# Two pair sums joined by an addition on GpSimd instead of an accumulating transfer, with a new order of the calls

## The chip, the cores and the metric

The kernel runs on the 8 cores of one Trainium2 chip. Each core takes 4 of the 32 images; nothing is exchanged between cores. The metric is the device time of the slowest core in microseconds (us). TensorE (PE) multiplies matrices, VectorE (DVE) and ScalarE (ACT) work on tiles, GpSimd (POOL) works on tiles and issues transfers of its own queue, and SyncE (SP) issues the loads and stores.

## The reference

Per image (256 channels, 64 x 64), in float32:

```python
edge = relu(bn(dwconv3x3(x, edge_w)))
avg = mean(x, axis=(2, 3))
att = sigmoid(relu(avg @ fc1_w.T) @ fc2_w.T)
fused = concatenate([x * att, edge], axis=1)
out = bn(einsum('bchw,oc->bohw', fused, fusion_w) + fusion_b)
out = dwconv3x3(out, deform_w)
out = bn(einsum('bchw,oc->bohw', out, balance_w) + balance_b)
return out * x
```

So: a depthwise 3x3 convolution, a 512-to-256 product, a second depthwise 3x3 convolution, a 256-to-256 product, and a product with x.

## The kernel before, in words

The 256 channels lie as two chunks (c = 0, 1) of 128 partitions. An image is cut into 4 strips of 16 rows, so a core has 16 strips, k = 0 to 15, and a tile of a strip is 128 x 1024. Each engine has its own list of calls, written out by hand: a head, `step(k)` for k = 2 to 14, and a tail. The engines meet only through semaphores. A step holds work of several strips at once:

- **First depthwise convolution of strip k + 1** (`acc1`, in PSUM). TensorE (`conv`, L315) does centre and one tap of chunk 0 with diagonal weights; ScalarE begins the sum of chunk 1 (`begin_acc1`, L555) and makes one or two products apart (`side1_out`, L581), which GpSimd joins and adds (`join_side1` L1009, `add_side1` L1022); VectorE adds the other six taps of each chunk (`conv1`, L832), the last of them into `edge`. `edge_out` (ScalarE, L566) applies norm and relu.
- **First product of strip k** (`w1` with u = 0 to 3, L384 and L398). Each `w1(k, u)` fills one of the two halves of `prod`, and `mix_out(k, u)` (ScalarE, L593) empties it into `mix`. `w1(k, 2)` waits for `mix_out(k, 0)`, `w1(k, 3)` for `mix_out(k, 1)`, and the second product `w2(k - 2, 0)` for `mix_out(k, 2)`.
- **Second depthwise convolution of strip k - 1** (`acc2`, one PSUM tile for both chunks in turn). ScalarE begins it (`begin_acc2`, L617); VectorE adds three taps (`conv2`, L860), the last into `y`. The other five taps are *side products*: ScalarE writes each into one of four tiles of `terms` (`side_out(k, n, c)`, L631). Of a strip and chunk, `sum_a` adds tiles 2 and 3 onto 0 and 1 in one accumulating transfer of 1 MB (L1032); `sum_c` adds tile 1 onto 0 (L1042); `sum_d` adds the fifth product (L1052); `finish_y` adds the sum to `y` (L1062). All four are calls of GpSimd.
- **Second product of strip k - 2** (`w2(k - 2, u)`, L442), then `times_x` (VectorE, L876), which multiplies by x and empties `prod`. `w2(k, 2)` waits for `times_x(k, 0)`, `w2(k, 3)` for `times_x(k, 1)`, and `w1(k + 1, 0)` for `times_x(k - 2, 2)`.

Once an image, `sum_x` (ScalarE, L544) sums each tile of x, TensorE multiplies the sums (`squeeze`, L332, which waits for all eight of them, and `excite`, L342), and ScalarE scales the weights (`attend`). In the head, `scale_row` (TensorE, L350) and `scale_w2` (VectorE, L807) scale the weights of the second product; `begin_acc2(0, 0)` waits for them. In the last strip TensorE does four taps of the second convolution too (`conv2` of TensorE, L366).

A wait on GpSimd blocks all that stands behind it there, the issue of transfers too. A matmul call in fp32 is two instructions of the trace.

Of the kernel before, what the change touches and what calls it, by code (L numbers as in the profile page):

```python
# [12 lines left out]
LAST = TOTAL - 1  # L13
# [69 lines left out]
def build(nc: bass.Bass, x, params, w1_t, w2_t, fc1_t, fc2_t, out):  # L83
# [3 lines left out]
    with ExitStack() as ctx:  # L87
# [207 lines left out]
        def _(pe):  # L295
# [194 lines left out]
            conv(3, 0, 0, 1)  # L490
            w1(1, 3)
# [38 lines left out]
        def _(act):  # L530
# [129 lines left out]
            def step(k):  # L660
                side_out(k - 1, 3, 0)
                sum_middle(k + 3, 0)
                mix_out(k, 0)
                begin_acc2(k - 1, 0)
                side1_out(k + 1, 0, 0)
                begin_acc1(k + 2, 0)
                side_out(k - 1, 0, 1)
                mix_out(k, 1)
                side_out(k - 1, 1, 1)
                side_out(k - 1, 2, 1)  # L670
                side_out(k - 1, 3, 1)
                sum_middle(k + 3, 1)
# [4 lines left out]
                side_out(k - 1, 4, 0)
                side1_out(k + 1, 1, 1)
                begin_acc2(k - 1, 1)
# [45 lines left out]
            side_out(0, 1, 1)
            side_out(0, 2, 1)
# [30 lines left out]
            side_out(LAST, 1, 1)
            side_out(LAST, 1, 0)

        @block.vector  # L760
        def _(dve):
# [118 lines left out]
            def step(k):  # L880
                conv1(k + 1, 1, 0, 1)
                conv1(k + 1, 0, 0, 1)
                conv1(k + 1, 1, 1, 2)
                conv1(k + 1, 0, 1, 2)
                conv1(k + 1, 0, 2, 3)
                conv1(k + 1, 1, 2, 3)
                conv1(k + 1, 0, 3, 4)
                conv1(k + 1, 1, 3, 4)
                conv1(k + 1, 0, 4, 5)
                conv2(k - 1, 0, 0, 1)  # L890
                conv1(k + 1, 0, 5, 6)
# [3 lines left out]
                conv2(k - 1, 0, 1, 2)
                conv2(k - 1, 0, 2, 3)
                times_x(k - 2, 0)
                conv1(k + 1, 1, 5, 6)
                times_x(k - 2, 1)
                conv2(k - 1, 1, 0, 1)  # L900
                times_x(k - 2, 2)
                conv2(k - 1, 1, 1, 2)
                conv2(k - 1, 1, 2, 3)
                conv2(k - 1, 1, 3, 4)
                conv2(k - 1, 1, 4, 5)
                conv2(k - 1, 1, 5, 6)
                conv2(k - 1, 0, 3, 4)
                conv2(k - 1, 0, 4, 5)
                conv2(k - 1, 0, 5, 6)
                conv2(k - 1, 1, 6, 7)  # L910
# [80 lines left out]
        def _(pool):  # L991
# [74 lines left out]
            def step(k):  # L1066
# [75 lines left out]
```

## Time and profile before

| | us |
|---|---|
| median of 3 runs | 437.89 (437.75 to 438.03) |
| the profiled execution | 437.66 |
| its span on the slowest core (core 1) | 435.9 |
| spans of the 8 cores | 434.9 to 435.9 |
| PE busy | 418.5 |
| DVE busy | 394.1 |
| ACT busy | 376.1 |
| POOL busy | 295.3 |

The span runs from the first to the last instruction of a core; the remaining 1.8 us of the profiled execution lie around it. The granted clock of TensorE was 0.999 to 1.000 on every core. Busy times are of instructions alone; where two instructions of an engine overlap, the time counts once. Columns of a timeline row are: start, duration, engine, line, operation, output and inputs, count, and in brackets the idle time before it with what ended it.

### The profile page before, as it was taken

The numbers are of one execution on the slowest core, as the hardware profiler recorded it, in microseconds if no ns is written. First come the engines' busy times: TensorE is split into PE (matmuls) and PEld (weight loads), VectorE is DVE, ScalarE is ACT, GpSimd is POOL, SyncE is SP. The second block draws the span as 40 slices with busy tenths as digits, with TensorE's granted clock in tenths as the row PEclk, the third lists the DMA queues.
The fourth block names the chain that finished last, engine by engine and source line by source line (L and its number), as shares of the span: only waits on it lengthen the run. The fifth ranks groups of instructions, "written<-read, shape, count | busy, mean of one in ns | idle before, by whom it ended". The sixth has DMA issues, their size and how long they took to land.

```text
span 435.9 us, 3750 instructions; the slowest of 8 cores (434.9 to 435.9 us)
## 1 busy us (share of the span) xinstructions
PE 418.5 (96%) x1036; PEld 184.3 (42%) x1036; DVE 394.1 (90%) x374; ACT 376.1 (86%) x430; POOL 295.3 (68%) x180
## 2 busy tenths in 40 slices
PE   2899999899999999999999999999999999999997
PEld 1344444344444444444444444444444444444442
DVE  4987799999999999999999999999999999955593
ACT  4676999999999999999999999999999889996200
POOL 1005366689669887879669887879669887885450
PEclk9999999999999999999999999999999999999999
DMA  7992474799879999898899999887857977798924
GB/s 180 272 337 85 97 144 96 142 236 213 183 210 200 233 245 245 192 239 208 180 200 210 239 242 247 190 205 144 203 123 166 222 145 194 147 224 179 173 113 177
DMA packets 19637, 83.67 MB, mean 192 GB/s; under 512 B 2448, under 2 KB 2464, under 8 KB 15776
## 3 DMA queue, kind: packets, MB, share of 16 engines
q0 software_dynamic: 8928, 48.24, 56.6%
q1 hardware_dynamic: 10688, 35.20, 23.9%
q8 instruction: 8, 0.13, 0.1%
q14 instruction: 13, 0.11, 0.1%
HBM read 18.42 MB, written 16.78 MB: 81 GB/s over the span
## 4 chain that ended last, share of the span: by engine, by line
PE 43%; ACT 25%; DVE 18%; issue 12%; DMA 2%; ACTq 0%; SPq 0%; DVEq 0%
PE ps_prod L442 13%; DVE ps_acc L832 10%; PE ps_prod L398 10%; PE ps_prod L384 10%; ACT terms L631 9%; PE ps_acc L315 6%; ACT unused L544 4%; ACT term L581 3%; DVE ps_acc L860 3%; PE ps_acc L366 3%; ACT mix L593 3%; ACT edge L566 2%; DVE xring L876 2%; ACT ps_acc L555 2%; ACT ps_acc L617 2%
## 5 line engine op out<-in xcount | busy, mean ns | idle before, releaser
L832 DVE SCALAR_TENSOR_TENSOR ps_acc<-xring,prm,ps_acc 128x1008 f32<-128x1008 f32 (+3 forms) x158 | 189.5, 1253 | 9.7 <-PE ps_acc L315 5.3
L631 ACT ACTIVATE terms<-mix,prm 128x1024 f32<-128x1024 f32 x152 | 165.8, 1139 | 0.0
L384 PE MATMUL ps_prod<-xring,w1x_att 128*128 128x512 f32 x256 | 120.6, 594 | 0.6 <-ACT mix L593 0.5
L398 PE MATMUL ps_prod<-edge,w1e 128*128 128x512 f32 x256 | 120.2, 592 | 0.0
L442 PE MATMUL ps_prod<-y,w_all 128*128 128x512 f32 x256 | 117.7, 595 | 1.1 <-ACT mix L593 1.1
L860 DVE SCALAR_TENSOR_TENSOR ps_acc<-mix,prm,ps_acc 128x1024 f32<-128x1024 f32 x66 | 84.6, 1283 | 11.1 <-ACT ps_acc L617 9.2
L1022 POOL TENSOR_TENSOR edge<-edge,term 128x1008 f32<-128x1008 f32 x30 | 65.5, 2183 | 37.7 <-DVE edge L832 35.5
L1062 POOL TENSOR_TENSOR y<-y,terms 128x1024 f32<-128x1024 f32 x32 | 80.7, 2522 | 11.6 <-DVE y L860 8.4
L1052 POOL TENSOR_TENSOR terms<-terms 128x1024 f32<-128x1024 f32 x28 | 73.1, 2610 | 4.3 <-DMA terms<-terms 3.6
L315 PE MATMUL ps_acc<-xring,diag 128*128 128x504 f32 (+1 forms) x152 | 73.3, 600 | 2.2 <-DVE edge L832 2.1
L384 PEld LDWEIGHTS ps_prod<-xring,w1x_att 128*128 128x128 f32 x256 | 48.2, 190 | 63.1 <-issue 58.3
L442 PEld LDWEIGHTS ps_prod<-y,w_all 128*128 128x128 f32 x256 | 47.8, 190 | 62.6 <-issue 49.5
L398 PEld LDWEIGHTS ps_prod<-edge,w1e 128*128 128x128 f32 x256 | 48.6, 190 | 60.8 <-issue 60.5
L1032 POOL DMA_DIRECT2D terms<-terms x32 | 28.3, 887 | 48.0 <-ACT terms L631 48.0
L593 ACT ACTIVATE mix<-ps_prod,bn 128x512 f32<-128x512 f32 x64 | 49.3, 771 | 11.7 <-PE ps_prod L398 7.2
L876 DVE SCALAR_TENSOR_TENSOR xring<-ps_prod,bn,xring 128x512 f32<-128x512 f32 x64 | 47.7, 747 | 12.5 <-PE ps_prod L442 12.5
L1009 POOL TENSOR_TENSOR term<-term 128x1008 f32<-128x1008 f32 (+1 forms) x15 | 35.3, 2355 | 22.6 <-ACT term L581 22.6
L581 ACT ACTIVATE term<-xring,prm 128x1008 f32<-128x1008 f32 (+1 forms) x45 | 50.6, 1125 | 0.0
L315 PEld LDWEIGHTS ps_acc<-xring,diag 128*128 128x128 f32 x152 | 28.8, 193 | 37.1 <-issue 33.6
L566 ACT ACTIVATE edge<-edge,bn 128x1024 f32<-128x1024 f32 x32 | 39.3, 1232 | 3.1 <-DVE edge L832 2.7
L860 DVE SCALAR_TENSOR_TENSOR y<-mix,prm,ps_acc 128x1024 f32<-128x1024 f32 x32 | 41.0, 1280 | 1.1
L832 DVE SCALAR_TENSOR_TENSOR edge<-xring,prm,ps_acc 128x1024 f32<-128x1024 f32 x32 | 40.8, 1275 | 0.2
(50 smaller groups left out, 166.2 us busy)
## 6 DMA issues: line engine op xcount, KB each, us to landing
terms<-terms POOLq DMA_DIRECT2D x30, 1024.0 KB, 7.2
xring<-in_x SPq DMA_DIRECT2D x32, 512.0 KB, 7.9
terms<-terms POOLq DMA_DIRECT2D x32, 512.0 KB, 6.2
out<-xring SPq DMA_DIRECT2D x30, 512.0 KB, 4.1
w1x_att<-in_w_t SPq DMA_DIRECT2D x4, 256.0 KB, 10.5
out<-xring SPq DMA_DIRECT2D x4, 256.0 KB, 2.4
w1e<-in_w_t SPq DMA_DIRECT2D x1, 256.0 KB, 13.6
w_all<-in_w_t SPq DMA_DIRECT2D x1, 256.0 KB, 15.1
```

What stands on the lines that cost most here:

```text
L315: mm = nc.tensor.matmul(in_rows(acc1[c][:, at:at + rows * WIDTH])[:, :, col:col + cols], diag[:, c, n, :], x_rows(k, c, half * HALF_ROWS + ...
L384: mm = nc.tensor.matmul(prod[:, u % 2, :], w1x_att[:, (k // STRIPS) % 2, cc, (u // 2) * P:(u // 2 + 1) * P], x_half(k, 2 * cc + u % 2), st ...
L398: mm = nc.tensor.matmul(prod[:, u % 2, :], w1e[:, cc, (u // 2) * P:(u // 2 + 1) * P], edge[:, k % 2, cc, half * HALF:(half + 1) * HALF], s ...
L442: mm = nc.tensor.matmul(prod[:, u % 2, :], w2_all[:, cc, o * P:(o + 1) * P], y[:, k % 2, cc, half * HALF:(half + 1) * HALF], start=(cc == ...
L581: nc.scalar.activation(term1_rows(n, c, top), x_rows(k, c, top + dy, ROWS - top, max(0, dx), WIDTH - 1), ACT.Copy, scale=prm[:, at:at + 1] ...
L593: nc.scalar.activation(rows, in_rows(prod[:, u % 2, :]), ACT.Identity, bias=bn[:, 1, 2 + o:3 + o], scale=bn[:, 0, 2 + o:3 + o]).then_inc(m ...
L631: nc.scalar.activation(in_rows(terms[:, c, k % TERM_BUFS, TERM_HOME[n], :]), mix_rows(k, c, tap), ACT.Copy, scale=prm[:, at:at + 1]).then_ ...
L832: nc.vector.scalar_tensor_tensor(out=home, in0=x_rows(k, c, top + dy, rows, col + dx, cols), scalar=prm[:, at:at + 1], in1=acc, op0=ALU.mu ...
L860: nc.vector.scalar_tensor_tensor(out=in_rows(home), in0=mix_rows(k, c, tap), scalar=prm[:, at:at + 1], in1=in_rows(acc2_of(k, c)[:]), op0= ...
L1022: nc.gpsimd.tensor_tensor(strip, strip, term1_rows(0, c), ALU.add).then_inc(side1_added[c], 1)
L1052: nc.gpsimd.tensor_tensor(tiles[:, 0, :], tiles[:, 0, :], tiles[:, 2, :], ALU.add).then_inc(summed[c]["d"], 1)
L1062: nc.gpsimd.tensor_tensor(y[:, k % 2, c, :], y[:, k % 2, c, :], terms[:, c, k % TERM_BUFS, 0, :], ALU.add).then_inc(y_ready[c], 1)
```

## The change

`sum_c` becomes a tensor addition on GpSimd; its semaphore then counts by 1, not 16. All else is the order of calls on the four engines, in head, step and tail. No call is added or dropped. The core of the diff:

```diff
         def named_before(k, c, name):
-            step = 1 if name == "d" else 16
+            step = 16 if name == "a" else 1
# sum_c, GpSimd
-                pool.dma_start(out=tiles[:, 0, :], in_=tiles[:, 1, :], accum_op=ALU.add
-                               ).then_inc(summed[c]["c"], 16)
+                nc.gpsimd.tensor_tensor(tiles[:, 0, :], tiles[:, 0, :], tiles[:, 1, :], ALU.add
+                                        ).then_inc(summed[c]["c"], 1)
# TensorE, step(k), behind the four w1
+                conv(k + 2, 0, 0, 0)
                 w2(k - 2, 0)
                 w2(k - 2, 1)
-                conv(k + 2, 0, 0, 0)
                 w2(k - 2, 2)
                 conv(k + 2, 0, 1, 0)
                 squeeze(k + 1)
+                w2(k - 2, 3)
                 conv(k + 2, 1, 0, 0)
-                w2(k - 2, 3)
# TensorE, head
             conv_all(0, 0)
-            scale_row()
             conv_all(0, 1)
...
             w1(0, 3)
+            scale_row()
             w1(1, 0)
# ScalarE, step(k), start
+                begin_acc2(k - 1, 0)
+                sum_middle(k + 3, 0)
+                begin_acc1(k + 2, 0)
                 side_out(k - 1, 3, 0)
-                sum_middle(k + 3, 0)
+                sum_middle(k + 3, 1)
                 mix_out(k, 0)
-                begin_acc2(k - 1, 0)
+                side_out(k - 1, 0, 1)
+                side_out(k - 1, 1, 1)
+                mix_out(k, 1)
...
# ScalarE, head
+            sum_middle(4, 0)
+            sum_middle(4, 1)
             attend(0)
...
-            sum_middle(4, 0)
             side_out(0, 4, 0)
-            mix_out(1, 1)
-            sum_middle(4, 1)
# GpSimd, step(k)
                 add_side1(k + 1, 0)
-                sum_c(k - 1, 0)
                 join_side1(k + 1, 1)
                 add_side1(k + 1, 1)
+                sum_c(k - 1, 0)
                 sum_c(k - 1, 1)
# VectorE, head
             diagonals()
-            scale_diagonals()
...
-            scale_w2()
...
             conv1(2, 0, 0, 1)
+            scale_diagonals()
...
             conv1(2, 0, 5, 6)
+            scale_w2()
# TensorE, tail, last calls ahead of w2(LAST - 1, 0)
-            w2(LAST - 2, 3)
             conv2(1, 1, 2)
             conv2(1, 0, 3)
             conv2(1, 1, 3)
+            w2(LAST - 2, 3)
+            conv2(0, 0, 2)
+            conv2(0, 1, 2)
+            conv2(0, 0, 3)
+            conv2(0, 1, 3)
```

**Place 1: ScalarE at the start of step(2).** L631 is `side_out`, L544 `sum_x`, L593 `mix_out`, L617 `begin_acc2`, L581 `side1_out`; the four L593 are `mix_out(2, 0)` to `mix_out(2, 3)`. Before:

```order
L631 ACTIVATE terms<-mix,prm 128x1024 x3
L544 ACTIVATE unused,sums<-xring 128x1024
L593 ACTIVATE mix<-ps_prod,bn 128x8x64
L617 ACTIVATE ps_acc<-mix,prm 128x1024
L581 ACTIVATE term<-xring,prm 128x1008
L631 ACTIVATE terms<-mix,prm 128x1024
L593 ACTIVATE mix<-ps_prod,bn 128x8x64
L631 ACTIVATE terms<-mix,prm 128x1024 x3
L544 ACTIVATE unused,sums<-xring 128x1024
L593 ACTIVATE mix<-ps_prod,bn 128x8x64
L581 ACTIVATE term<-xring,prm 128x1008
L593 ACTIVATE mix<-ps_prod,bn 128x8x64
```

and now:

```order
L617 ACTIVATE ps_acc<-mix,prm 128x1024
L544 ACTIVATE unused,sums<-xring 128x1024
L631 ACTIVATE terms<-mix,prm 128x1024
L544 ACTIVATE unused,sums<-xring 128x1024
L593 ACTIVATE mix<-ps_prod,bn 128x8x64
L631 ACTIVATE terms<-mix,prm 128x1024 x2
L593 ACTIVATE mix<-ps_prod,bn 128x8x64
L581 ACTIVATE term<-xring,prm 128x1008
L631 ACTIVATE terms<-mix,prm 128x1024 x2
L593 ACTIVATE mix<-ps_prod,bn 128x8x64
L581 ACTIVATE term<-xring,prm 128x1008 x2
L593 ACTIVATE mix<-ps_prod,bn 128x8x64
```

The second sum of x and `begin_acc2` moved ahead of `mix_out(2, 0)`; between the second and the third `mix_out` three rows' work stands where four stood.

**Place 2: TensorE in step(2), from `w1(2, 3)` on.** L384 and L398 are a `w1`, L442 is `w2`, L315 is `conv`; the rows end with the start of step(3). Before:

```order
L384 MATMUL ps_prod<-xring,w1x_att 128x512 x2
L398 MATMUL ps_prod<-edge,w1e 128x512 x2
L442 MATMUL ps_prod<-y,w_all 128x512 x4
L315 MATMUL ps_acc_0<-xring,diag 128x512
L442 MATMUL ps_prod<-y,w_all 128x512 x2
L315 MATMUL ps_acc_0<-xring,diag 128x512
L442 MATMUL ps_prod<-y,w_all 128x512 x2
L315 MATMUL ps_acc_0<-xring,diag 128x8x63 x2
L384 MATMUL ps_prod<-xring,w1x_att 128x512 x2
```

and now:

```order
L384 MATMUL ps_prod<-xring,w1x_att 128x512 x2
L398 MATMUL ps_prod<-edge,w1e 128x512 x2
L315 MATMUL ps_acc_0<-xring,diag 128x512
L442 MATMUL ps_prod<-y,w_all 128x512 x6
L315 MATMUL ps_acc_0<-xring,diag 128x512
L442 MATMUL ps_prod<-y,w_all 128x512 x2
L315 MATMUL ps_acc_0<-xring,diag 128x8x63 x2
L384 MATMUL ps_prod<-xring,w1x_att 128x512 x2
```

The first `conv` moved ahead of `w2(0, 0)`; three `w2` follow it in a row.

**Place 3: GpSimd in one step, from `add_side1(k + 1, 0)` (L1022) to `finish_y(k - 1, 0)` (L1062).** Before:

```order
L1022 TENSOR_TENSOR edge<-edge,term 128x16x63
L1042 DMA terms<-terms 128x1024
L1009 TENSOR_TENSOR term<-term 128x1008
L1022 TENSOR_TENSOR edge<-edge,term 128x16x63
L1042 DMA terms<-terms 128x1024
L1052 TENSOR_TENSOR terms<-terms 128x1024
L1032 DMA terms<-terms 128x2048
L1062 TENSOR_TENSOR y<-y,terms 128x1024
```

and now:

```order
L1022 TENSOR_TENSOR edge<-edge,term 128x16x63
L1009 TENSOR_TENSOR term<-term 128x1008
L1022 TENSOR_TENSOR edge<-edge,term 128x16x63
L1042 TENSOR_TENSOR terms<-terms 128x1024 x2
L1052 TENSOR_TENSOR terms<-terms 128x1024
L1032 DMA terms<-terms 128x2048
L1062 TENSOR_TENSOR y<-y,terms 128x1024
```

The two transfers of L1042 became two additions in a row behind both L1022.

**Place 4: VectorE in one step of a middle strip, from the fourth `conv1` on.** `ps_acc_0` and `ps_acc_1` are the two chunks of the first convolution, `ps_acc` is `acc2`. Before:

```order
L832 SCALAR_TENSOR_TENSOR ps_acc_0<-xring,prm,ps_acc_0 128x1024
L832 SCALAR_TENSOR_TENSOR ps_acc_0<-xring,prm,ps_acc_0 128x16x63
L832 SCALAR_TENSOR_TENSOR ps_acc_1<-xring,prm,ps_acc_1 128x16x63
L832 SCALAR_TENSOR_TENSOR ps_acc_0<-xring,prm,ps_acc_0 128x16x63
L832 SCALAR_TENSOR_TENSOR ps_acc_1<-xring,prm,ps_acc_1 128x16x63
L832 SCALAR_TENSOR_TENSOR ps_acc_0<-xring,prm,ps_acc_0 128x16x63
L860 SCALAR_TENSOR_TENSOR ps_acc<-mix,prm,ps_acc 128x1024
L832 SCALAR_TENSOR_TENSOR edge<-xring,prm,ps_acc_0 128x1024
L832 SCALAR_TENSOR_TENSOR ps_acc_1<-xring,prm,ps_acc_1 128x16x63
L860 SCALAR_TENSOR_TENSOR ps_acc<-mix,prm,ps_acc 128x1024
L860 SCALAR_TENSOR_TENSOR y<-mix,prm,ps_acc 128x1024
```

and now:

```order
L832 SCALAR_TENSOR_TENSOR ps_acc_0<-xring,prm,ps_acc_0 128x1024
L832 SCALAR_TENSOR_TENSOR ps_acc_1<-xring,prm,ps_acc_1 128x16x63
L832 SCALAR_TENSOR_TENSOR ps_acc_0<-xring,prm,ps_acc_0 128x16x63
L860 SCALAR_TENSOR_TENSOR ps_acc<-mix,prm,ps_acc 128x1024
L832 SCALAR_TENSOR_TENSOR ps_acc_0<-xring,prm,ps_acc_0 128x16x63
L860 SCALAR_TENSOR_TENSOR ps_acc<-mix,prm,ps_acc 128x1024
L832 SCALAR_TENSOR_TENSOR ps_acc_0<-xring,prm,ps_acc_0 128x16x63
L832 SCALAR_TENSOR_TENSOR ps_acc_1<-xring,prm,ps_acc_1 128x16x63
L832 SCALAR_TENSOR_TENSOR edge<-xring,prm,ps_acc_0 128x1024
L832 SCALAR_TENSOR_TENSOR ps_acc_1<-xring,prm,ps_acc_1 128x16x63
L860 SCALAR_TENSOR_TENSOR y<-mix,prm,ps_acc 128x1024
```

Before, the second row goes on with the sum of the first, and the last with that of the row ahead of it; now no row goes on with the sum of the row right ahead of it. The same holds for the rest of the step: 15 additions, then the four `times_x` in turn with the three `conv2` of chunk 1.

## Rows read from the trace of the kernel before

**Rows 1.** The page: busy time, share of the span, instructions of each engine.

```profile
PE 418.5 (96%) x1036; PEld 184.3 (42%) x1036; DVE 394.1 (90%) x374; ACT 376.1 (86%) x430; POOL 295.3 (68%) x180
```

**Rows 2.** Waits over the whole span: who waited for whom, us in total, times, longest.

```profile
POOL terms L1032 <- ACT terms L631: 48.0, 26, 5.3
...
PE ps_acc L350 <- DVE y L799: 8.6, 1, 8.6
...
PE ps_acc L315 <- DVE edge L832: 2.1, 1, 2.1
...
PE ps_prod L332 <- ACT unused L544: 1.5, 3, 0.6
```

**Rows 3.** Timeline of TensorE, head, steps 2 and 3.

```profile
52.68 1.98 PE L384 MATMUL ps_prod<-xring,w1x_att 128*128 128x512 f32 x4 [0.16 <-ACT mix L593]
...
66.49 1.88 PE L384 MATMUL ps_prod<-xring,w1x_att 128*128 128x512 f32 x4
...
73.90 1.98 PE L384 MATMUL ps_prod<-xring,w1x_att 128*128 128x512 f32 x4 [0.38 <-ACT mix L593]
...
82.49 3.70 PE L442 MATMUL ps_prod<-y,w_all 128*128 128x512 f32 x8 [1.12 <-ACT mix L593]
...
92.87 1.88 PE L384 MATMUL ps_prod<-xring,w1x_att 128*128 128x512 f32 x4
...
118.67 1.88 PE L384 MATMUL ps_prod<-xring,w1x_att 128*128 128x512 f32 x4
```

**Rows 4.** Windows of two steps: busy time of each engine, clock, DMA share, GB/s.

```profile
240.79:264.80 24.01, 24.01 (x57) 10.64 (x56) 23.90 (x22) 23.16 (x26) 20.81 (x12) 1.00 0.99 239
264.80:288.80 24.00, 24.00 (x57) 10.60 (x56) 23.89 (x23) 23.72 (x28) 19.01 (x12) 1.00 0.92 215
```

**Rows 5.** Timeline of TensorE, step 11, which holds a squeeze.

```profile
310.18 0.55 PE L332 MATMUL ps_prod<-sums,fc 128*16 128x1 f32 x16 [0.61 <-ACT unused L544]
...
314.90 1.45 PE L384 MATMUL ps_prod<-xring,w1x_att 128*128 128x512 f32 x3
```

**Rows 6.** Timeline of VectorE: one addition of the head, step 9, start of step 10.

```profile
18.68 1.28 DVE L832 SCALAR_TENSOR_TENSOR edge<-xring,prm,ps_acc 128x1024 f32<-128x1024 f32 x1
...
240.57 10.83 DVE L832 SCALAR_TENSOR_TENSOR ps_acc<-xring,prm,ps_acc 128x1008 f32<-128x1008 f32 x9
...
254.87 1.28 DVE L860 SCALAR_TENSOR_TENSOR ps_acc<-mix,prm,ps_acc 128x1024 f32<-128x1024 f32 x1
256.19 1.28 DVE L860 SCALAR_TENSOR_TENSOR y<-mix,prm,ps_acc 128x1024 f32<-128x1024 f32 x1
257.39 0.75 DVE L876 SCALAR_TENSOR_TENSOR xring<-ps_prod,bn,xring 128x512 f32<-128x512 f32 x1
...
264.92 10.50 DVE L832 SCALAR_TENSOR_TENSOR ps_acc<-xring,prm,ps_acc 128x1008 f32<-128x1008 f32 x9
```

**Rows 7.** Timeline of ScalarE, step 2.

```profile
73.07 0.78 ACT L593 ACTIVATE mix<-ps_prod,bn 128x512 f32<-128x512 f32 x1
...
77.50 3.23 ACT L631 ACTIVATE terms<-mix,prm 128x1024 f32<-128x1024 f32 x3
...
81.66 0.78 ACT L593 ACTIVATE mix<-ps_prod,bn 128x512 f32<-128x512 f32 x1
```

**Rows 8.** Timeline of GpSimd, steps 9 and 10.

```profile
262.15 0.86 POOL L1042 DMA_DIRECT2D terms<-terms  x1
262.80 2.62 POOL L1052 TENSOR_TENSOR terms<-terms 128x1024 f32<-128x1024 f32 x1
...
269.00 2.66 POOL L1062 TENSOR_TENSOR y<-y,terms 128x1024 f32<-128x1024 f32 x1
271.32 2.67 POOL L1052 TENSOR_TENSOR terms<-terms 128x1024 f32<-128x1024 f32 x1
```

**Rows 9.** DMA issues: tiles, queue, count, KB each, median us to landing.

```profile
terms<-terms POOLq DMA_DIRECT2D x30, 1024.0 KB, 7.2
```

**Rows 10.** Timeline of GpSimd, the last `finish_y`.

```profile
423.23 2.35 POOL L1062 TENSOR_TENSOR y<-y,terms 128x1024 f32<-128x1024 f32 x1 [2.39 <-DVE y L860]
```

More of the change, by code:

```diff
@@ L660, in step @@
             def step(k):
+                begin_acc2(k - 1, 0)
+                sum_middle(k + 3, 0)
+                begin_acc1(k + 2, 0)
                 side_out(k - 1, 3, 0)
[L662 removed]
+                sum_middle(k + 3, 1)
                 mix_out(k, 0)
[L664 removed]
+                side_out(k - 1, 0, 1)
+                side_out(k - 1, 1, 1)
+                mix_out(k, 1)
                 side1_out(k + 1, 0, 0)
[L666 to L669, printed above, removed]
                 side_out(k - 1, 2, 1)
                 side_out(k - 1, 3, 1)
[L672 removed]
                 mix_out(k, 2)
                 side1_out(k + 1, 0, 1)
+                side1_out(k + 1, 1, 1)
                 mix_out(k, 3)
+                side_out(k - 1, 4, 0)
+                begin_acc2(k - 1, 1)
                 sum_end(k + 4, 0)
[L677 to L679 removed]
                 begin_acc1(k + 2, 1)
@@ L694, in _ @@
             sum_x(1, 0)
+            sum_x(1, 1)
             side1_out(1, 0, 0)
-            sum_x(1, 1)
+            side1_out(1, 0, 1)
+            side1_out(1, 1, 1)
             sum_x(2, 0)
-            edge_out(0, 0)
             sum_x(2, 1)
@@ L701, in _ @@
             sum_x(3, 1)
-            side1_out(1, 0, 1)
+            edge_out(0, 0)
             edge_out(0, 1)
@@ L705, in _ @@
             more_diagonals()
+            sum_middle(4, 0)
+            sum_middle(4, 1)
             attend(0)
+            edge_out(1, 0)
             mix_out(0, 0)
-            side1_out(1, 1, 1)
+            side1_out(2, 0, 0)
+            begin_acc1(2, 1)
             mix_out(0, 1)
@@ L884, in step @@
                 conv1(k + 1, 0, 1, 2)
+                conv1(k + 1, 1, 2, 3)
                 conv1(k + 1, 0, 2, 3)
-                conv1(k + 1, 1, 2, 3)
+                conv2(k - 1, 0, 0, 1)
                 conv1(k + 1, 0, 3, 4)
+                conv2(k - 1, 0, 1, 2)
+                conv1(k + 1, 0, 4, 5)
                 conv1(k + 1, 1, 3, 4)
-                conv1(k + 1, 0, 4, 5)
-                conv2(k - 1, 0, 0, 1)
                 conv1(k + 1, 0, 5, 6)
                 conv1(k + 1, 1, 4, 5)
+                conv2(k - 1, 0, 2, 3)
+                conv1(k + 1, 1, 5, 6)
+                times_x(k - 2, 0)
+                conv2(k - 1, 1, 0, 1)
+                times_x(k - 2, 1)
+                conv2(k - 1, 1, 1, 2)
+                times_x(k - 2, 2)
+                conv2(k - 1, 1, 2, 3)
+                conv2(k - 1, 0, 3, 4)
+                conv2(k - 1, 1, 3, 4)
+                conv2(k - 1, 0, 4, 5)
+                conv1(k + 1, 1, 6, 7)
+                conv2(k - 1, 1, 4, 5)
                 conv1(k + 1, 0, 6, 7)
+                conv2(k - 1, 1, 5, 6)
+                conv2(k - 1, 1, 6, 7)
+                conv2(k - 1, 0, 5, 6)
+                conv2(k - 1, 0, 6, 7)
                 conv1(k + 1, 0, 7, 8)
[L895 to L910, printed above, removed]
+                times_x(k - 2, 3)
                 conv2(k - 1, 1, 7, 8)
-                conv2(k - 1, 0, 6, 7)
-                conv1(k + 1, 1, 6, 7)
+                conv1(k + 1, 1, 7, 8)
                 conv2(k - 1, 0, 7, 8)
-                times_x(k - 2, 3)
-                conv1(k + 1, 1, 7, 8)
             diagonals()
-            scale_diagonals()
             conv1(0, 0, 0, 1)
@@ L1077, in step @@
                 sum_d(k - 1, 1)
+            join_side1(1, 1)
             add_side1(1, 0)
-            join_side1(1, 1)
             add_side1(1, 1)
             sum_a(0, 0)
+            add_side1(2, 0)
+            sum_a(0, 1)
             join_side1(2, 1)
             sum_c(0, 0)
-            add_side1(2, 0)
-            sum_a(0, 1)
-            sum_d(0, 0)
             add_side1(2, 1)
             sum_c(0, 1)
+            sum_d(0, 0)
+            sum_a(1, 0)
             finish_y(0, 0)
-            sum_a(1, 0)
             sum_d(0, 1)
@@ L1094, in _ @@
                 step(k)
+            finish_y(LAST - 2, 1)
             sum_a(LAST - 1, 1)
-            finish_y(LAST - 2, 1)
+            sum_a(LAST, 0)
+            sum_a(LAST, 1)
             sum_c(LAST - 1, 0)
             sum_c(LAST - 1, 1)
-            sum_a(LAST, 0)
-            sum_a(LAST, 1)
             finish_y(LAST - 1, 0)
             finish_y(LAST - 1, 1)
+            finish_y(LAST, 1)
             finish_y(LAST, 0)
-            finish_y(LAST, 1)
 def kernel(**inputs):
```

82 lines of the change are left out of this document (38 added, 44 removed).

## The prediction

> **What bounds the kernel now.** I read the busy line of the page first: TensorE is busy for 96% of the span, no other engine for more than 90% [rows 1]. Two windows of one step each then show it busy for all of 24.0 us, with 56 matmul instructions: 24.01 / 56 = 0.429 us each [rows 4]. So a step cannot be shorter than 24.0 us unless TensorE gets less to do, and the change gives it the same matmuls. The only time to be had is where TensorE waits. The waits over the span say where: 8.6 us at the very start, 2.1 us for the first strip's edge, 1.5 us in three squeezes, the rest small [rows 2]. The timeline of TensorE shows two long steps: step 2 lasts from 66.49 to 92.87, 26.38 us, of which 0.38 and 1.12 are shown as waits for `mix_out`, and step 3 until 118.67, 25.80 us [rows 3]. The other steps with a squeeze last longer than 24.0 too: step 11 goes from 288.80 to 314.90, 26.1 us, with a wait of 0.61 for the sums of x [rows 4, 5].
>
> VectorE and ScalarE are nearly as full as TensorE (23.9 and 23.2 to 23.7 of 24.0), GpSimd is not (19.0 to 20.8) [rows 4]; it waits 48.0 us for side products ahead of its 1 MB transfers [rows 2]. So an order that moves a wait by a few tenths can take TensorE's cover away.
>
> **GpSimd's new work.** `sum_c` as a transfer holds GpSimd from 262.15 to 262.80, 0.65 us [rows 8]. As an addition it costs what the neighbouring addition of the same size costs from start to start: 271.32 - 269.00 = 2.32 us [rows 8]. Two per step: 2 x (2.32 - 0.65) = +3.3 us. By starts, GpSimd's step is 2 `finish_y` and 2 `sum_d` at 2.32, 2 `add_side1` at about 2.1, one `join_side1` at about 2.4 (both estimates from the 2.32 for their fewer elements and a wait of the semaphore), and 4 issues at 0.65: 18.5 us; with the change 21.8 of 24.0. It fits, with 2.2 us to spare, and the wait for side products [rows 2] is what covers it. What leans on it: the 1 MB transfer of chunk 1 leaves at about 11.5 us into the step, lands 7.2 us later at the latest seen median [rows 9], 18.7, and its `sum_c` starts at about 22.4 behind both `add_side1` and the other `sum_c`; `finish_y` of chunk 1 then ends at about 11.5 of the next step, and its `w2` comes 27 us after that. Price on the path: nothing. If GpSimd's cover were gone, each further tenth of its step would be a tenth of TensorE's. GpSimd's transfer queue loses 30 transfers of 512 KB; no wait of TensorE in [rows 2] is for a transfer, so I credit that with 0, and with no loss either.
>
> VectorE beside GpSimd: the addition at 254.87 lasts 1.28 us, in a stretch in which GpSimd adds too; the one of the same size at 18.68, in the head ahead of all of GpSimd's additions, lasts 1.28 as well [rows 6]. So more GpSimd work should not lengthen VectorE's. The Trainium skill (SBUF — State Buffer, Who interferes with whom) says that the two share one pair of ports, taken for a whole instruction, and that a VectorE instruction with two SBUF inputs contends with a GpSimd one that reads SBUF, while one with a single SBUF input does not. Here each VectorE addition has one tensor in SBUF and one in PSUM; by that rule, the trace agrees.
>
> **VectorE's new order.** An addition that goes on with the sum of the one ahead of it starts 1.32 us after it (254.87 to 256.19), another 1.20 (256.19 to 257.39) [rows 6]: 0.12 for each such pair. Step 9 to step 10 takes 264.92 - 240.57 = 24.35 us from first to first addition [rows 6], three such pairs included. The new step has none: 24.35 - 0.36 = 23.99 us. That alone gives TensorE nothing, but is needed for what follows.
>
> **TensorE's new order in a step.** I count from the start of `w1(k, 0)`. The four `w1` end at 32 x 0.429 = 13.7. The first `conv(k + 2, ...)` now stands right there; before it had until 17.2. It waits for VectorE's last addition of chunk 0, now the 12th of the step. `times_x(k - 2, 3)` can start at 22.5 (end of `w2(k - 2, 3)` at 52 x 0.429 = 22.3, and 0.2 for the hand-over), and takes 0.66 us: the next VectorE step starts at 23.2 - 24.0 = -0.8. Eleven additions of 1.18 (the 1.20 of the row, less for 1008 elements) and a last one of 1.28 end at 13.4. So the cover is 0.2 to 0.3 us. I take no stall. In return `w2(k - 2, 0)` comes 0.86 us later, and `mix_out(k, 2)` and `mix_out(k, 3)` have that much longer.
>
> **Step 2.** Before, ScalarE works off three side products (from 77.50), a sum of x and only then `mix_out(2, 2)` (81.66), for which TensorE waits 1.12 us; ahead of that, `mix_out(2, 0)` at 73.07 came 0.38 late [rows 3, 7]. Those four take 81.66 - 77.50 = 4.16 us from start to start, 1.04 each; a `mix_out` of 0.78 hands over after about 0.66 [rows 7]. First the start of the step: `scale_row` moves from TensorE's idle start (8.6 us of wait, not filled: the next wait, 2.1 us for VectorE's edge, stays, since its eight additions start with the first load either way) to behind `w1(0, 3)`, where TensorE is full: 4 short instructions, +0.5 us. Of what TensorE lost in the head before, the gap at 52.68 is the one shown, 0.16 us and a restart of the pipeline of about as much [rows 3]; `mix_out(0, 3)`, its cause, now stands ahead of four products. So +0.5 - 0.4 = +0.1, and `w1(2, 0)` starts at 66.6. ScalarE reaches `mix_out(2, 0)` at about 73.0 again: `edge_out(2, 1)` and one side product from 66.5, `begin_acc2` from 68.7, sum, side product, sum. TensorE waits 0.35. From there to `mix_out(2, 2)` are two side products, `mix_out(2, 1)`, one product apart and two side products: 0.66 + 2.1 + 0.66 + 3.1 = 6.5, so 79.5. It needs to be there at 81.6 and is: the 1.12 goes, and with it the 0.88 us by which step 2 is longer than 24.0 + 0.38 + 1.12 (restarts that the modelled ends of matmuls cover). `finish_y(0, 1)` is done at about 79.9, before that `w2` too. Step 2 takes 24.0 + 0.4 = 24.4 us against 26.4: with the +0.1 of the head **-1.9 us**.
>
> **Squeezes.** TensorE reaches the squeeze at 48 x 0.429 = 20.6. In a settled step `mix_out(k, 3)` starts at 13.9, when its product is there. Behind it stand one side product, `begin_acc2`, a sum, `begin_acc1`, a sum: 0.66 + 5 x 1.04 = 5.9, so 19.8 and a hand-over, 20.0. Before, one more product and a late `mix_out(k, 3)` stood there. The three waits sum to 1.5 with 0.6 as the longest and step 11's at 0.61 [rows 2, 5], so 0.6 in steps 7 and 11 and 0.3 in step 3. Those of steps 7 and 11 go: **-1.2 us**. In step 3 ScalarE is still 1.2 us behind from step 2, so the wait there becomes 0.6 where it was 0.3: **+0.3 us**.
>
> **Tail.** TensorE is full from step 14 to the last `w2`. Its last own taps are now chunk 0's. From the last of them two additions of VectorE that go on with each other (2 x 1.32), a `times_x` (0.66), an addition (1.28) and `finish_y` (2.35) must be done before `w2(15, 0)`: 6.9 us and a hand-over, 7.0 [rows 6, 10]. TensorE has four `w2` (16 x 0.429 = 6.9 us) as cover, and before 0.9 more, as chunk 1 is needed second. The new order is short by 0.1: 0, at most +0.3.
>
> **Sum**, against the profiled execution's 437.66 us (span 435.9 and 1.8 around it): -1.9 - 1.2 + 0.3 = -2.8, so 434.9. The median of the runs is 0.23 above that execution, so I name **435.0 us**. The terms of unknown size: step 2 between -0.9 and -2.4, squeezes between 0 and -1.5, tail 0 to +0.3. Own range 434.0 to 436.3.
>
> **Rivals.**
> - *VectorE becomes the bound (slower).* The new first `conv` has 0.2 to 0.3 us of cover. If the 0.12 for each pair don't come back, VectorE's step is 24.35, not 23.99, and TensorE follows it through its 12 steps from step 3 on: 12 x 0.35 = +4.2, so 439.1. It decides from 0.23 us a step (12 x 0.23 = 2.8). For it speaks that VectorE is at 23.9 of 24.0; against it, the rows of pairs.
> - *GpSimd's additions hold VectorE up.* If each of the two new additions kept one of VectorE's waiting for half its own 2.32 us, 2.3 us a step: 434.9 + 12 x 2.3 = 462.5. The equal durations of [rows 6] speak against it.
> - *The waits only move (same).* ScalarE has 23.2 to 23.7 of 24.0 to do; another order may make it late elsewhere, and `scale_row` costs 0.5: 437.5.
> - *Half of it.* Step 2 or the squeezes come, not both: 436.2.
> - *All of it.* Every wait behind the first strip's edge goes: 2.4 (step 2), 1.5 (squeezes): 433.8.
>
> **How the numbers follow.** The forecast has 0.52, half of it 0.14, all of it 0.05, the waits only move 0.13, VectorE as the bound 0.13, contention 0.03. Faster by over 0.2% (0.9 us, about what a measurement of this kernel can tell): 0.52 + 0.14 + 0.05 = 0.71; within: 0.13; slower: 0.16. The range leaves out contention, most of VectorE as the bound and the end of all of it: 433.8 to 438.2.
>
> **What would show it.** After the change: step 2 of TensorE from its first `w1` to the next at 24.4 us with one wait near 0.35; no wait of `squeeze` for L544 in steps 7 and 11; all other steps at 24.0; in VectorE's timeline no start-to-start time of 1.3; L1042 as an addition of 2.3 to 2.7 us, GpSimd at about 345 us busy (295 + 30 x 1.7); VectorE's durations unchanged. Wrong would be a wait of TensorE's L315 for L832 in every step, or of L442 for L1062.

## The result

The changed kernel takes 435.84 us (median of 4 runs, 435.65 to 435.98) where the kernel before takes 437.96 us (4 runs, the three above and one more beside the changed kernel; 437.75 to 438.53). The ratio is 0.9953, with a 95% interval of 0.9941 to 0.9965: 1.5 to 2.6 us faster, 2.1 in the middle. Forecast were 435.0 us and 2.9 us less than the median shown then.

The profiled execution took 435.97 us, with a span of 434.2 us on its slowest core (core 6; the eight cores lie between 432.4 and 434.2). The execution before took 437.66 with a span of 435.9 on core 1. The page of the changed kernel, busy times and the 1 MB transfers of `terms`:

```profile
PE 419.3 (97%) x1036; PEld 184.9 (43%) x1036; DVE 390.8 (90%) x374; ACT 377.4 (87%) x430; POOL 338.0 (78%) x180
...
terms<-terms POOLq DMA_DIRECT2D x30, 1024.0 KB, 7.0
```

GpSimd is busy for 338.0 us where it was 295.3 [rows 1]; VectorE has 3.3 us less, ScalarE 1.3 more. Of the 32 accumulating transfers of 512 KB, 2 are left (the `sum_a` of the last strip). The 1 MB transfers land after 7.0 us where it was 7.2 [rows 9]. The groups of instructions by line show the prices of single operations (mean ns of one behind the busy time, then idle time ahead). The first line is of before, the others of now:

```profile
L832 DVE SCALAR_TENSOR_TENSOR ps_acc<-xring,prm,ps_acc 128x1008 f32<-128x1008 f32 (+3 forms) x158 | 189.5, 1253 | 9.7 <-PE ps_acc L315 5.3
```

```profile
L832 DVE SCALAR_TENSOR_TENSOR ps_acc<-xring,prm,ps_acc 128x1008 f32<-128x1008 f32 (+3 forms) x158 | 190.5, 1251 | 6.8 <-PE ps_acc L315 3.1
...
L1042 POOL TENSOR_TENSOR terms<-terms 128x1024 f32<-128x1024 f32 x30 | 71.4, 2415 | 0.0
```

The new addition (L1042) takes 2415 ns by its record, in the 2.3 to 2.7 us that were forecast. VectorE's additions take 1251 ns where they took 1253; GpSimd's 43 us of further work have not lengthened them.

The waits over the whole span, of TensorE (PE), its weight loads (PEld) and GpSimd, with us in total, times and longest:

```profile
POOL terms L1032 <- ACT terms L631: 27.1, 11, 5.7
...
PEld ps_acc L315 <- DVE edge L832: 5.1, 13, 0.9
...
PE ps_prod L332 <- DVE xring L876: 1.5, 3, 0.6
```

GpSimd's wait for side products fell from 48.0 to 27.1 us [rows 2]: the new additions lie in it. No wait of TensorE for `mix_out` is shown any more. The squeezes (L332) still wait for 1.5 us in three times, as in [rows 2], but for another releaser: VectorE's `times_x` (L876) where it was ScalarE's sum of x (L544). The part on the squeezes below comes back to that.

The timeline of TensorE for the head and steps 2 and 3 answers to [rows 3]:

```profile
66.78 1.88 PE L384 MATMUL ps_prod<-xring,w1x_att 128*128 128x512 f32 x4
...
73.64 1.98 PE L384 MATMUL ps_prod<-xring,w1x_att 128*128 128x512 f32 x4
...
80.77 1.13 PE L315 MATMUL ps_acc<-xring,diag 128*128 128x512 f32 x2
81.73 5.31 PE L442 MATMUL ps_prod<-y,w_all 128*128 128x512 f32 x12
...
91.15 1.88 PE L384 MATMUL ps_prod<-xring,w1x_att 128*128 128x512 f32 x4
...
112.54 0.54 PE L332 MATMUL ps_prod<-sums,fc 128*16 128x1 f32 x16 [0.64 <-DVE xring L876]
...
117.25 1.88 PE L384 MATMUL ps_prod<-xring,w1x_att 128*128 128x512 f32 x4
```

Step 2 now lasts from 66.78 to 91.15, 24.37 us; step 3 until 117.25, 26.10 us. Neither of the two waits for `mix_out` in step 2 is there, and the gap at 52.68 has gone as well. The middle steps are still full of TensorE, as the windows show, which answer to [rows 4] (the last one is step 11, with its squeeze):

```profile
239.16:263.17 24.01, 24.01 (x57) 10.63 (x56) 24.01 (x23) 23.76 (x27) 22.79 (x12) 1.00 0.74 186
263.17:287.18 24.01, 24.01 (x58) 10.64 (x57) 23.64 (x23) 24.01 (x27) 22.71 (x12) 1.00 0.72 175
287.18:313.06 25.88, 25.46 (x77) 11.46 (x76) 24.14 (x23) 24.49 (x33) 24.23 (x13) 1.00 0.53 132
```

TensorE has 24.01 of 24.01 us in both middle steps; GpSimd has 22.8 and 22.7 where it had 20.8 and 19.0, the DMA engines 0.74 and 0.72 where they had 0.99 and 0.92. TensorE's pace there is what it was.

Put together by stretches of TensorE's timeline (start of the first `w1` of a step to that of the next; us; before is core 1, after is core 6):

| stretch | before | after | difference | forecast |
|---|---|---|---|---|
| ScalarE's first `begin_acc1` to `w1(2, 0)` | 57.94 | 57.99 | +0.05 | +0.1 |
| step 2 | 26.38 | 24.37 | -2.01 | -2.0 |
| step 3 (squeeze) | 25.80 | 26.10 | +0.30 | +0.3 |
| steps 4 to 6 | 72.02 | 72.02 | 0 | 0 |
| step 7 (squeeze) | 26.10 | 25.89 | -0.21 | -0.6 |
| steps 8 to 10 | 72.02 | 72.02 | 0 | 0 |
| step 11 (squeeze) | 26.09 | 25.88 | -0.21 | -0.6 |
| steps 12 and 13 | 48.02 | 48.02 | 0 | 0 |
| step 14 | 21.04 | 21.02 | -0.02 | 0 |
| `w1(15, 0)` to the last `times_x` | 48.71 | 48.91 | +0.20 | 0 to +0.3 |
| sum | | | -1.90 | -2.8 |

The first stretch begins where the first load has landed (8.55 before, 8.79 after), since that differs from core to core and execution to execution by up to 1.9 us in these two traces (6.70 to 8.55 on the eight cores before, 6.90 to 8.79 after). With the 0.24 us by which it was later here and 0.05 less behind the last `times_x`, the table gives -1.7, the difference of the spans.

The choice of the cores does not make the table. From the first load to step 3 the eight cores took 84.3 to 85.1 us before and 82.4 now; step 3 took 25.80 to 25.87 before and 26.10 to 26.13 now, steps 7 and 11 took 26.09 to 26.15 before and 25.88 to 25.89 now.

### The profile page after: what moved, and what is told of

The parts are those of the page before. It is cut to its first block, busy times and chain, and to the rows that moved or that the text cites. A ratio compares the mean times of both kernels' runs of the same rounds, so it can differ in the third digit from the quotient of the medians.

```text
span 434.2 us, 3749 instructions; the slowest of 8 cores (432.4 to 434.2 us)
## 1 busy us (share of the span) xinstructions
PE 419.3 (97%) x1036; PEld 184.9 (43%) x1036; DVE 390.8 (90%) x374; ACT 377.4 (87%) x430; POOL 338.0 (78%) x180
## 4 chain that ended last, share of the span: by engine, by line
PE 70%; DVE 13%; ACT 8%; issue 6%; DMA 2%; SPq 0%; DVEq 0%; ACTq 0%
PE ps_prod L442 21%; PE ps_prod L398 17%; PE ps_prod L384 17%; PE ps_acc L315 12%; DVE ps_acc L832 6%; ACT terms L631 3%; PE ps_acc L366 3%; DVE ps_acc L860 3%; DVE xring L876 2%; DMA xring<-in_x 2%; ACT mix L593 1%; ACT term L581 1%; DVE y L860 1%; ACT ps_acc L617 1%; DVE edge L832 1%
## 5 line engine op out<-in xcount | busy, mean ns | idle before, releaser
L832 DVE SCALAR_TENSOR_TENSOR ps_acc<-xring,prm,ps_acc 128x1008 f32<-128x1008 f32 (+3 forms) x158 | 190.5, 1251 | 6.8 <-PE ps_acc L315 3.1
L631 ACT ACTIVATE terms<-mix,prm 128x1024 f32<-128x1024 f32 x152 | 167.3, 1139 | 0.1
L384 PE MATMUL ps_prod<-xring,w1x_att 128*128 128x512 f32 x256 | 120.6, 593 | 0.0
L398 PE MATMUL ps_prod<-edge,w1e 128*128 128x512 f32 x256 | 120.2, 593 | 0.0
L442 PE MATMUL ps_prod<-y,w_all 128*128 128x512 f32 x256 | 116.0, 595 | 0.0
L1022 POOL TENSOR_TENSOR edge<-edge,term 128x1008 f32<-128x1008 f32 x30 | 66.0, 2199 | 27.2 <-DVE edge L832 26.0
L1062 POOL TENSOR_TENSOR y<-y,terms 128x1024 f32<-128x1024 f32 x32 | 80.2, 2518 | 7.2 <-DVE y L860 3.7
L315 PE MATMUL ps_acc<-xring,diag 128*128 128x504 f32 (+1 forms) x152 | 75.5, 615 | 10.2 <-DMA xring<-in_x 10.1
L398 PEld LDWEIGHTS ps_prod<-edge,w1e 128*128 128x128 f32 x256 | 48.6, 190 | 60.8 <-issue 60.7
L384 PEld LDWEIGHTS ps_prod<-xring,w1x_att 128*128 128x128 f32 x256 | 48.4, 190 | 61.0 <-issue 59.4
L442 PEld LDWEIGHTS ps_prod<-y,w_all 128*128 128x128 f32 x256 | 47.9, 190 | 61.2 <-issue 54.1
L1042 POOL TENSOR_TENSOR terms<-terms 128x1024 f32<-128x1024 f32 x30 | 71.4, 2415 | 0.0
L1052 POOL TENSOR_TENSOR terms<-terms 128x1024 f32<-128x1024 f32 x28 | 70.8, 2527 | 0.0
L876 DVE SCALAR_TENSOR_TENSOR xring<-ps_prod,bn,xring 128x512 f32<-128x512 f32 x64 | 47.7, 746 | 17.9 <-PE ps_prod L442 17.5
L593 ACT ACTIVATE mix<-ps_prod,bn 128x512 f32<-128x512 f32 x64 | 49.3, 772 | 9.9 <-PE ps_prod L398 7.3
L1032 POOL DMA_DIRECT2D terms<-terms x32 | 28.3, 893 | 34.8 <-ACT terms L631 27.1
L315 PEld LDWEIGHTS ps_acc<-xring,diag 128*128 128x128 f32 x152 | 29.4, 197 | 46.5 <-issue 41.1
L581 ACT ACTIVATE term<-xring,prm 128x1008 f32<-128x1008 f32 (+1 forms) x45 | 49.1, 1127 | 0.0
L832 DVE SCALAR_TENSOR_TENSOR edge<-xring,prm,ps_acc 128x1024 f32<-128x1024 f32 x32 | 40.8, 1275 | 0.2
```

The costliest lines, as they stand in the source:

```text
L315: mm = nc.tensor.matmul(in_rows(acc1[c][:, at:at + rows * WIDTH])[:, :, col:col + cols], diag[:, c, n, :], x_rows(k, c, half * HALF_ROWS + ...
L384: mm = nc.tensor.matmul(prod[:, u % 2, :], w1x_att[:, (k // STRIPS) % 2, cc, (u // 2) * P:(u // 2 + 1) * P], x_half(k, 2 * cc + u % 2), st ...
L398: mm = nc.tensor.matmul(prod[:, u % 2, :], w1e[:, cc, (u // 2) * P:(u // 2 + 1) * P], edge[:, k % 2, cc, half * HALF:(half + 1) * HALF], s ...
L442: mm = nc.tensor.matmul(prod[:, u % 2, :], w2_all[:, cc, o * P:(o + 1) * P], y[:, k % 2, cc, half * HALF:(half + 1) * HALF], start=(cc == ...
L631: nc.scalar.activation(in_rows(terms[:, c, k % TERM_BUFS, TERM_HOME[n], :]), mix_rows(k, c, tap), ACT.Copy, scale=prm[:, at:at + 1]).then_ ...
L832: nc.vector.scalar_tensor_tensor(out=home, in0=x_rows(k, c, top + dy, rows, col + dx, cols), scalar=prm[:, at:at + 1], in1=acc, op0=ALU.mu ...
```

## The experiments

No further kernel was run. What follows rests on the two traces alone, so a cause in it is read or argued, and not shown by taking it away. Four comparisons would have told the main points apart; they weren't tried, and stay open:

- The new order with `sum_c` as a transfer again:

```diff
-                nc.gpsimd.tensor_tensor(tiles[:, 0, :], tiles[:, 0, :], tiles[:, 1, :], ALU.add
-                                        ).then_inc(summed[c]["c"], 1)
+                pool.dma_start(out=tiles[:, 0, :], in_=tiles[:, 1, :], accum_op=ALU.add
+                               ).then_inc(summed[c]["c"], 16)
```

- The old order with the addition. These two together would say whether the 2.1 us are the order's alone. The traces show that the time gained lies in step 2, where TensorE had waited for ScalarE's `mix_out`, and at the squeezes, and none at a transfer; that speaks for the order, but the new order was not seen without the addition.
- `times_x(k - 2, 2)` one addition earlier, in the steps with a squeeze alone, against the cause named below. In the other steps VectorE would have to wait there for the product, about 0.5 us by the rows of step 9 (an estimate: `w2(7, 2)` hands over at about 259.1, and VectorE would be there at 258.60), and in step 9 it had 0.04 us to spare:

```diff
+                times_x(k - 2, 2)
                 conv2(k - 1, 1, 1, 2)
-                times_x(k - 2, 2)
```

- The last `w2` with chunk 1's product first, against the cause named for the tail.

## Why the prediction was right, and where a term was off

**What bounds the kernel: right.** TensorE's steps without a squeeze last 24.00 to 24.01 us before and after. The change of time lies in step 2, the steps with a squeeze and the tail.

**GpSimd's price: hidden as forecast, its cover misread by a whole step.** Here is GpSimd's step 9 after the change:

```profile
243.10 0.87 POOL L1032 DMA_DIRECT2D terms<-terms  x1 [0.25 <-POOL terms L1052]
243.71 2.66 POOL L1062 TENSOR_TENSOR y<-y,terms 128x1024 f32<-128x1024 f32 x1
246.03 2.66 POOL L1052 TENSOR_TENSOR terms<-terms 128x1024 f32<-128x1024 f32 x1
249.21 2.37 POOL L1062 TENSOR_TENSOR y<-y,terms 128x1024 f32<-128x1024 f32 x1 [0.52 <-POOL terms L1052]
251.51 0.87 POOL L1032 DMA_DIRECT2D terms<-terms  x1
252.76 2.14 POOL L1022 TENSOR_TENSOR edge<-edge,term 128x1008 f32<-128x1008 f32 x1 [0.38 <-DVE edge L832]
...
259.38 4.70 POOL L1042 TENSOR_TENSOR terms<-terms 128x1024 f32<-128x1024 f32 x2
264.03 2.37 POOL L1052 TENSOR_TENSOR terms<-terms 128x1024 f32<-128x1024 f32 x1
```

There is hardly a gap: in these rows the waits are 0.25, 0.52 and 0.38 us. The two additions of L1042 take 264.03 - 259.38 = 4.65 us from start to start, 2.32 each, to the hundredth what the neighbouring addition had cost in [rows 8].

`finish_y` of chunk 1 starts at 249.21 and ends at 251.58, 12.4 us into the step; 11.5 were reckoned. It is the 16th of the 32 rows of L1062, so it is `finish_y(7, 1)`, and the product that needs it, `w2(7, 0)`, stands in this same step 9 of TensorE:

```profile
253.75 5.31 PE L442 MATMUL ps_prod<-y,w_all 128*128 128x512 f32 x12
```

Its first two matmuls read chunk 0, and the next two, from 254.61 on, chunk 1. So the cover is 254.61 - 251.58 = 3.0 us, where the prediction had "its `w2` comes 27 us after that": it took the `w2` of one step later, 24 us too late. In steps 4, 8 and 12, which follow a squeeze, less is left: in step 4 `finish_y(2, 1)` ends at 128.10 + 2.37 = 130.47, and `w2(2, 0)` starts at 131.84 and reads chunk 1 from 132.70 on, 2.2 us. The 0.86 us by which the new order moved the first `w2` back are part of it. "Price on the path: nothing" came true with 2 to 3 us in hand, and in part by luck: the reason given for it was wrong.

GpSimd's busy time is 338 us and not 345: the 1.7 us for each addition were the difference from start to start, but a transfer's record had lasted 0.93 us (27.9 us for the 30 of L1042 before), so 71.4 - 27.9 = 43.5 us came on top. Whether a fuller GpSimd could slow VectorE: it didn't, in the rows on L832 above.

**VectorE's pairs: right, and the cover thinner than reckoned.** The rows of VectorE answer to [rows 6]:

```profile
238.34 7.17 DVE L832 SCALAR_TENSOR_TENSOR ps_acc<-xring,prm,ps_acc 128x1008 f32<-128x1008 f32 x6
...
251.33 1.27 DVE L832 SCALAR_TENSOR_TENSOR edge<-xring,prm,ps_acc 128x1024 f32<-128x1024 f32 x1
...
260.45 1.27 DVE L860 SCALAR_TENSOR_TENSOR y<-mix,prm,ps_acc 128x1024 f32<-128x1024 f32 x1
261.68 0.75 DVE L876 SCALAR_TENSOR_TENSOR xring<-ps_prod,bn,xring 128x512 f32<-128x512 f32 x1
262.35 7.01 DVE L832 SCALAR_TENSOR_TENSOR ps_acc<-xring,prm,ps_acc 128x1008 f32<-128x1008 f32 x6
```

From first to first addition of step 9 to step 10 it takes 262.35 - 238.34 = 24.01 us, where it took 24.35; forecast were 23.99. Where nothing holds it, a `times_x` starts 1.19 us after the addition ahead of it (208.37 to 209.56 in the rows of step 7 below); here it is 1.23 us (260.45 to 261.68), so 0.04 of the 24.01 are a wait for TensorE. Otherwise VectorE runs without a gap. Its last addition of chunk 0 (251.33, 1.27 us) ends at 252.60. TensorE's weight load for the first `conv`, which waits for it, starts right behind, in the timeline of the weight loads of the same step:

```profile
252.04 0.19 PEld L398 LDWEIGHTS ps_prod<-edge,w1e 128*128 128x128 f32 x1 [0.24 <-issue]
252.66 0.43 PEld L315 LDWEIGHTS ps_acc<-xring,diag 128*128 128x128 f32 x2 [0.43 <-DVE edge L832]
```

A weight load has 0.24 us of idle time ahead of it in an undisturbed row; this one has 0.43, and the addition's end at 252.60 is what it waited for. The matmul behind it still started in time (the step is 24.01 long). Over the span it is 5.1 us in 13 such waits of the weight loads, and TensorE's own rows show none of them: the cover held, but with next to nothing left where 0.2 to 0.3 us were reckoned. The reckoning ended at the start of the matmul and left out the weight load ahead of it, 0.19 us. In step 2 it did not hold entirely: the `conv` at 80.77 starts 0.15 us after the eighth matmul behind 77.18 would have let it (77.18 + 8 x 0.429 = 80.61). VectorE's addition had ended at 79.44 + 1.27 = 80.71 there. The rival in which VectorE becomes the bound was that close. It did not come; that the 0.12 for each pair came back fits the 24.01 us, where three pairs at 0.12 would have made 24.01 - 0.04 + 0.36 = 24.33 (an estimate; no run has the new order with the pairs).

**Step 2: the big wait as forecast, the sum right to 0.03 us partly by luck.** ScalarE's rows of step 2, which answer to [rows 7]:

```profile
72.82 0.77 ACT L593 ACTIVATE mix<-ps_prod,bn 128x512 f32<-128x512 f32 x1
...
79.33 0.78 ACT L593 ACTIVATE mix<-ps_prod,bn 128x512 f32<-128x512 f32 x1
```

`mix_out(2, 0)` starts at 72.82 where 73.0 was reckoned, `mix_out(2, 2)` at 79.33 where it was 79.5. Before, the third stood behind a sum of x and started at 81.66. TensorE's first `w2` starts at 81.73 and not at 82.49. The step is 0.36 us longer than 24.01, and the forecast had 0.35 for one wait at `mix_out(2, 0)`. No such wait is shown. In its place stand three small pieces: from 73.64 to 75.47 it takes 1.83 us where four matmuls take 1.72 (0.11), the `conv` at 80.77 comes 0.15 late, and from there to 81.73 it takes 0.96 where two matmuls take 0.86 (0.10). The size came out, the place only in part. That `scale_row` costs 0.5 us and the gaps of the head give as much back is the +0.05 of the first stretch: L350 stands at 49.09 to 49.53.

**The squeezes: the step that failed.** The prediction said "Those of steps 7 and 11 go: -1.2 us"; they gave 0.42. It priced the wait by its named releaser alone, the sums of x, and these came as reckoned. In step 7, which starts at 189.27, the last sum is read out here (ScalarE):

```profile
208.04 1.04 ACT L544 ACTIVATE unused<-xring 128x1024 int8<-128x1024 f32 x1
208.99 0.19 ACT L544 ACTIVATION_READ_ACCUMULATOR unused<-xring 128x1 f32 x1
```

The read-out ends at 209.18, 19.9 us into the step (forecast 19.8 and a hand-over), 0.7 us before TensorE gets there. But the squeeze has a second wait, which the prediction left out: it writes the first half of `prod`, and this has to be emptied by `times_x(k - 2, 2)`. VectorE's and TensorE's rows:

```profile
208.37 1.27 DVE L860 SCALAR_TENSOR_TENSOR ps_acc<-mix,prm,ps_acc 128x1024 f32<-128x1024 f32 x1
209.56 0.74 DVE L876 SCALAR_TENSOR_TENSOR xring<-ps_prod,bn,xring 128x512 f32<-128x512 f32 x1
```

```profile
209.01 1.02 PE L315 MATMUL ps_acc<-xring,diag 128*128 128x512 f32 x2
210.45 0.54 PE L332 MATMUL ps_prod<-sums,fc 128*16 128x1 f32 x16 [0.41 <-DVE xring L876]
...
215.16 1.88 PE L384 MATMUL ps_prod<-xring,w1x_att 128*128 128x512 f32 x4
```

`times_x(5, 2)` is the one at 209.56. It stands behind an addition from 208.37, and ends at 210.30; the squeeze starts at 210.45. The row shows 0.41 us of idle time; from the start that a full TensorE would have had, 209.01 + 2 x 0.429 = 209.87, it is 0.58. Its product had been ready at about 209.2 (209.01 is the start of the matmul behind it, and the hand-over takes 0.2), so 0.4 of the 0.58 are VectorE's order, and the rest would stay. In the trace of before the same wait ends almost together with the sums, and so was not named there (step 11, VectorE and ScalarE):

```profile
309.25 0.75 DVE L876 SCALAR_TENSOR_TENSOR xring<-ps_prod,bn,xring 128x512 f32<-128x512 f32 x1
```

```profile
309.93 0.20 ACT L544 ACTIVATION_READ_ACCUMULATOR unused<-xring 128x1 f32 x1
```

309.25 + 0.75 = 310.00 for `times_x`, 309.93 + 0.20 = 310.13 for the sums, and the squeeze at 310.18 [rows 5]. The two ends lie 0.13 us apart, but the hand-overs differ too. In the 24 squeezes of before (three on each of the eight cores) TensorE starts 0.04 to 0.06 us after the end of the sums; in the 24 of now, which wait for `times_x`, 0.14 to 0.16 after its end. So without the sums the squeeze of step 11 would have started at about 310.00 + 0.15 = 310.15 (an estimate) instead of 310.18: the wait that was taken away was worth 0.03 us. The rest of the 0.21 came with `times_x`, which ended 310.00 - 288.80 = 21.20 us into the step before and ends 210.30 - 189.27 = 21.03 now, 0.17 earlier. Both rows of before were there to be read.

In step 3 the wait of 0.64 us was forecast as 0.6, from the sums of a ScalarE still late. By the trace the sums were read out 0.98 us ahead of the squeeze at 112.54, and it too waited for `times_x` (ScalarE and VectorE):

```profile
111.34 0.22 ACT L544 ACTIVATION_READ_ACCUMULATOR unused<-xring 128x1 f32 x1
```

```profile
111.65 0.75 DVE L876 SCALAR_TENSOR_TENSOR xring<-ps_prod,bn,xring 128x512 f32<-128x512 f32 x1
```

The number was right by luck, and the releaser was not.

**The tail: within its bounds.** It is 0.20 us longer. VectorE's last taps and `times_x`, and GpSimd's last `finish_y`, which answers to [rows 10]:

```profile
422.09 0.75 DVE L876 SCALAR_TENSOR_TENSOR xring<-ps_prod,bn,xring 128x512 f32<-128x512 f32 x1 [0.23 <-PE ps_prod L442]
423.94 0.75 DVE L876 SCALAR_TENSOR_TENSOR xring<-ps_prod,bn,xring 128x512 f32<-128x512 f32 x1 [1.10 <-PE ps_prod L442]
425.86 0.75 DVE L876 SCALAR_TENSOR_TENSOR xring<-ps_prod,bn,xring 128x512 f32<-128x512 f32 x1 [1.17 <-PE ps_prod L442]
427.57 0.75 DVE L876 SCALAR_TENSOR_TENSOR xring<-ps_prod,bn,xring 128x512 f32<-128x512 f32 x1 [0.97 <-PE ps_prod L442]
```

```profile
421.37 2.35 POOL L1062 TENSOR_TENSOR y<-y,terms 128x1024 f32<-128x1024 f32 x1 [2.80 <-DVE y L860]
```

`times_x` of the last strip's first product starts 1.92 us after the one ahead of it (423.94 to 425.86), where a `w2` takes 1.71 (425.86 to 427.57). Before, the first of these two distances was 1.72:

```profile
425.80 0.75 DVE L876 SCALAR_TENSOR_TENSOR xring<-ps_prod,bn,xring 128x512 f32<-128x512 f32 x1 [1.10 <-PE ps_prod L442]
427.52 0.75 DVE L876 SCALAR_TENSOR_TENSOR xring<-ps_prod,bn,xring 128x512 f32<-128x512 f32 x1 [0.96 <-PE ps_prod L442]
```

The last `finish_y` ends at 421.37 + 2.35 = 423.72. Of what `w2(15, 0)` waits for, `times_x(14, 2)` ended at 422.84, so `finish_y` of chunk 0 is the later. This is the mechanism that the prediction gave, by elimination and not by a run.

**The sum.** -2.8 was forecast for the span's part, -1.9 measured by the table. Of the 0.9 us between, 0.8 is the squeezes, 0.2 the tail, and the head gave 0.05 back. The kernel did get faster, and 435.84 lies in the range (433.8 to 438.2) and in the own range (434.0 to 436.3). The rivals "the waits only move" and "half of it" each got a piece: step 2 came and most of the squeezes did not, since their wait moved from ScalarE to VectorE.

## What to carry to other kernels

A wait in a profile has one name, the releaser that came last; before pricing its removal, list every semaphore that the waiting instruction needs and read when each was signalled, since the gain ends at the second of them, and add to each the time of its hand-over (here 0.05 us from ScalarE's sums to TensorE, 0.15 from VectorE's `times_x`). For a cover, count to the very call that reads the result, in the step in which it runs; a mistake of one step makes 3 us look like 27. When one engine is full in every step, cheap work can be moved onto an engine with idle time at no price, as long as what leans on that engine keeps its cover (here 2 to 3 us), and all gain or loss is then in the few places where the full engine waits: a table of its step lengths, before and after, finds them to the hundredth. An order that lets the full engine wait for one that is just as full works only as long as the second one's step is no longer: here, in step 9, VectorE's 24.01 us with 0.04 of waiting in them against TensorE's 24.01. Such causes, read from two traces, are a reason for the next run and don't take its place.

## What was not expected of the hardware

TensorE's first matmuls ran at half the later pace. In the trace of before, weight loads of the first convolution come at 9.86, 10.88 and 11.73 and then every 0.43 us; in the changed kernel, where `scale_row` no longer runs ahead of them, seven come about 0.85 us apart before the pace doubles:

```profile
11.11 0.34 PEld L315 LDWEIGHTS ps_acc<-xring,diag 128*128 128x128 f32 x1 [0.52 <-issue]
11.96 0.34 PEld L315 LDWEIGHTS ps_acc<-xring,diag 128*128 128x128 f32 x1 [0.52 <-issue]
...
15.35 0.34 PEld L315 LDWEIGHTS ps_acc<-xring,diag 128*128 128x128 f32 x1 [0.50 <-issue]
16.19 0.24 PEld L315 LDWEIGHTS ps_acc<-xring,diag 128*128 128x128 f32 x1 [0.50 <-issue]
16.66 0.19 PEld L315 LDWEIGHTS ps_acc<-xring,diag 128*128 128x128 f32 x1 [0.23 <-issue]
```

The granted clock is given as 1.00 in that stretch, the level of 2.4 GHz, as in the one behind it; TensorE had run nothing before 10.12 now, and the four matmuls of `scale_row` from 8.60 to 9.79 before. The 16 matmuls took 10.1 us until the next group (10.12 to 20.24) where they took 8.0 before, and used up the 2.1 us that TensorE had waited there for VectorE's first edge [rows 2]; measured from ScalarE's first instruction on the loaded x, the next group starts at 11.45 us, as before (11.47). So it cost nothing here; by these numbers it would have cost 2 us in a place without such a wait (an estimate: 10.1 - 8.0). What of that is the missing `scale_row` and what is the engine's start as such isn't told apart by two traces.
